# Down products of four batches in one go, one batch for each column tile

### What does this kernel compute?

```python
x = x + einsum('bct,bcd->bdt', x, weights[condition])   # 64 x 128 x 2048
Bx = einsum('bni,bri->bnr', x, B[adapter_ids])          # down: 2048 -> 16
x = x + einsum('bnr,bor->bno', Bx, A[adapter_ids])      # up: 16 -> 2048
```

### Which lines change?

- Batches go by lots of four. In the down product each of the four column tiles takes one batch, adds all 16 chunks of it in PSUM, and its weights `b_sel` hold the 16 columns twice (32 columns). The total, `spread` and the copy of the partial sums are gone.
- VectorE makes the terms from the 128 x 128 sum in five operations, then copies them by quadrants of 32 partitions, sixteen copies for a lot, into one `v_terms` for each batch. The order of the terms is changed to match.
- `finish` writes its result over `y_sb` (now eight slots, four of them sharing memory with `a_terms`), and the store reads it there; ScalarE's copy waits for the store of eight batches earlier.
- TensorE puts one down product behind the first bank of a lot, and one up product behind each batch. After the last mix, four batches are finished by banks instead of two.
- In the prologue GpSimd and ScalarE share the copies of the terms of `A`, GpSimd builds no `spread`, the small weights are loaded before `down_b`, ScalarE's first copy comes early, and eleven matmuls of a constant run on TensorE before the first mix.

```diff
-V_TERM = [1, 1, 1, 2, 2, 2, 3, 3]
-A_TERM = [1, 2, 3, 1, 2, 3, 1, 2]
+V_TERM = [1, 2, 1, 2, 1, 2, 3, 3]
+A_TERM = [1, 1, 2, 2, 3, 3, 1, 2]
...
+    LOT = 4
...
-    SLOTS = 4
...
-    LEAD = SLOTS + 2
-    WHOLE = N - 2
+    X_SLOTS = 4
+    Y_SLOTS = 2 * LOT
+    LOTS = N // LOT
+    BODIES = N // Y_SLOTS
+    LEAD = Y_SLOTS
+    WHOLE = N - LOT
...
+    WARM = 11
...
+            load_w(2)
+            load(2, 2)
+            load_w(3)
+            load(3, 3)
             sp.dma_start(b_all[:, :], down_b.rearrange("p a k r -> p (a k r)")).then_inc(b_loaded, 16)
...
+                for k in range(Y_SLOTS):
+                    load(i * Y_SLOTS + (k + LEAD), k % X_SLOTS)
+                    store(i * Y_SLOTS + k, k)
...
+            def select_b(b, t, lots):
+
+                which = pool.value_load(adapter_sb[0:1, bass.ds(b, 1)], min_val=0, max_val=ADAPTERS - 1)
+                wait(pool, part_made, lots)
+                chosen = b_all[:, bass.ds(which * (CHUNKS * R), CHUNKS * R)].rearrange("p (c r) -> p c r", r=R)
+                for half in range(2):
+                    nc.gpsimd.tensor_copy(b_sel[t][:, :, half, :], chosen).then_inc(b_ready, 1)
...
+            def repeat_terms(i):
+                terms = a_terms[:, part_of(i), :, :]
+                pool.wait_ge(first_term, i + 1)
+                nc.gpsimd.tensor_copy(terms[:, :, groups_of[1][2], :], terms[:, :, groups_of[1][0], :])
+                pool.wait_ge(second_term, i + 1)
+                nc.gpsimd.tensor_copy(terms[:, :, groups_of[2][2], :], terms[:, :, groups_of[2][0], :]
+                                      ).then_inc(terms_pool, 1)
...
             first_w(0)
             first_w(1)
...
+            first_w(2)
+            repeat_terms(0)
+            first_w(3)
+            repeat_terms(1)
...
-            def down(b, k, p, side):
-
-                pe.wait_ge(y_kept, GROUPS * (b + 1))
-                pe.wait_ge(b_ready, b + 1)
-                if side == 0:
-                    wait(pe, v_step, 3 * p - 1)
-                cols = slice(side * D, (side + 1) * D)
-                for q in range(CHUNKS // TILES):
-                    for t in range(TILES):
-                        c = q * TILES + t
-                        last = nc.tensor.matmul(part_cols[Q * t:Q * t + R, cols], b_sel[side][:, c * R:(c + 1) * R],
-                                                y_sb[k][:, c * D:(c + 1) * D], start=(q == 0),
-                                                stop=(q == CHUNKS // TILES - 1), tile_position=(0, Q * t))
-                if side == 1:
-                    last.then_inc(part_made, 1)
-
-            def total(p):
-
-                pe.wait_ge(part_kept, p + 1)
-                nc.tensor.matmul(v_cols, spread[:, :, :].rearrange("p j r -> p (j r)"), part_sb[:, :],
-                                 start=True, stop=True).then_inc(v_made, 1)
...
+            def down(lot, half):
+
+                pe.wait_ge(y_kept, QUARTERS * LOT * (lot + 1))
+                pe.wait_ge(b_ready, 2 * LOT * (lot + 1))
+                wait(pe, v_step, STEPS * lot - 2)
+                for c in range(CHUNKS):
+                    for t in range(LOT):
+                        last = nc.tensor.matmul(part[Q * t:Q * (t + 1), :],
+                                                b_sel[t][:, c, :, :].rearrange("p h r -> p (h r)"),
+                                                y_sb[half * LOT + t][:, c * D:(c + 1) * D], start=(c == 0),
+                                                stop=(c == CHUNKS - 1), tile_position=(0, Q * t))
+                last.then_inc(part_made, 1)
...
+            def lot_step(lot, half, landed):
+
+                before = half * LOT
+                for t in range(LOT):
+                    b = lot * LOT + t
+                    for q in range(QUARTERS):
+                        mix(b, before + t, q, landed)
+                        if t == 0 and q == 0:
+                            down(lot - 1, 1 - half)
+                    up(b - LOT, t)
+
+            pe.wait_ge(warm_set, 1)
+            for _ in range(WARM):
+                nc.tensor.matmul(up_ps[:, 0:BANK], warm[:, 0:P], warm[:, :], start=True, stop=True)
             pe.wait_ge(built, 4)
...
+            down(LOTS - 1, 1)
+            for t in range(LOT):
+                up_by_bank(WHOLE + t, t)
...
+            def split_v(lot):
+
+                first = STEPS * lot
+                dve.wait_ge(part_made, lot + 1)
+                nc.vector.tensor_copy(v_one[:, :], part).then_inc(v_step, 1)
+                dve.wait_ge(v_step, first + 1)
+                nc.vector.tensor_tensor(v_rest[:, :], part, v_one[:, :], ALU.subtract).then_inc(v_step, 1)
+                nc.vector.scalar_tensor_tensor(out=v_pair[:, :], in0=v_one[:, :], scalar=minus_odd[:, 0:1],
+                                               in1=part, op0=ALU.mult, op1=ALU.add).then_inc(v_step, 1)
+                dve.wait_ge(v_step, first + 3)
+                nc.vector.tensor_copy(v_two[:, :], v_rest[:, :]).then_inc(v_step, 1)
+                dve.wait_ge(v_step, first + 4)
+                nc.vector.tensor_tensor(v_three[:, :], v_rest[:, :], v_two[:, :], ALU.subtract).then_inc(v_step, 1)
+                dve.wait_ge(v_step, first + 5)
+                for t in range(LOT):
+                    own = slice(Q * t, Q * (t + 1))
+                    for quad in range(LOT):
+                        terms = v_pair if quad < 3 else v_three
+                        last = nc.vector.tensor_copy(v_terms[t][Q * quad:Q * (quad + 1), :], terms[own, :])
+                    last.then_inc(v_ready, 1)
...
-                nc.vector.tensor_tensor(z_sb[k], y_sb[k][:, :], up_ps[:, :], ALU.add).then_inc(z_done, 1)
+                nc.vector.tensor_tensor(y_sb[k], y_sb[k], up_ps[:, :], ALU.add).then_inc(z_done, 1)
...
+            def lot_rest(b, k, lot, which):
                 pick_a(which[0], 0)
                 pick_a(which[1], 1)
+                split_v(lot)
+                finish(b - 4, (k - 4) % Y_SLOTS)
+                pick_a(which[2], 0)
+                finish(b - 3, (k - 3) % Y_SLOTS)
+                pick_a(which[3], 1)
+                finish(b - 2, (k - 2) % Y_SLOTS)
...
+            for t in range(LOT):
+                finish_by_bank(WHOLE + t, (WHOLE + t) % Y_SLOTS)
+                if t < 2:
+                    pick_a(last[t + 2], t)
```

More of the change, by code:

```diff
@@ L87, in sem @@
             return ctx.enter_context(nc.semaphore(name))
-        x_sb = [sb(f"x_sb{s}", [C, T]) for s in range(SLOTS)]
-        y_sb = [sb(f"y_sb{s}", [P, CHUNKS * D]) for s in range(SLOTS)]
+        x_sb = [sb(f"x_sb{s}", [C, T]) for s in range(X_SLOTS)]
+        y_all = sb("y_all", [P, Y_SLOTS, T])
+        y_sb = [y_all[:, s, :] for s in range(Y_SLOTS)]
+        a_terms = (y_all[:, LOT:Y_SLOTS, :].rearrange("p s n -> p (s n)").bitcast(BF16)
+                   .rearrange("p (m j r) -> p m j r", j=TERMS, r=R))
         cond_sb = sb("cond_sb", [1, N], I32)
@@ L93, in cond_mix_adapter_kernel @@
         w_all = sb("w_all", [C, S * D])
-        w_first = [sb(f"w_first{b}", [C, D]) for b in range(SLOTS)]
+        w_first = [sb(f"w_first{b}", [C, D]) for b in range(LOT)]
         b_all = sb("b_all", [P, ADAPTERS * CHUNKS * R])
@@ L107, in cond_mix_adapter_kernel @@
         ident_bf = sb("ident_bf", [P, P], BF16)
[L108 to L115, removed]
+        minus_odd = sb("minus_odd", [P, 1])
+        warm = sb("warm", [P, BANK], BF16)
+        act_first = sb("act_first", [P, 1], BF16)
+        v_one = sb("v_one", [P, D], BF16)
+        v_rest = sb("v_rest", [P, D])
+        v_two = sb("v_two", [P, D], BF16)
+        v_pair = sb("v_pair", [P, D], BF16)
+        v_three = sb("v_three", [P, D], BF16)
+        v_terms = [sb(f"v_terms{t}", [P, D], BF16) for t in range(LOT)]
         y_ps = [ctx.enter_context(nc.psum_tensor(f"y_ps{i}", [P, BANK], F32)) for i in range(Y_BANKS)]
@@ L161, in cond_mix_adapter_kernel, with part_of, banks_before, load @@
         block = ctx.enter_context(nc.Block())
-        LOT = ADAPTERS * CHUNKS // PARTS
-        def lot(part):
-            return slice(part * LOT, (part + 1) * LOT)
+        HALF_A = ADAPTERS * CHUNKS // PARTS
+        def part_of(i):
+            return slice(i * HALF_A, (i + 1) * HALF_A)
+        def banks_before(b):
+            return WHOLE + (b - WHOLE) * QUARTERS
+        groups_of = {term: [j for j in range(TERMS) if A_TERM[j] == term] for term in (1, 2, 3)}
+        a_flat = a_stack[:, :, :].rearrange("p a n -> p (a n)")
         @block.sync
         def _(sp):
-            def load(b, slot):
-                wait(sp, y_made, GROUPS * (b - SLOTS + 1))
-                sp.dma_start(x_sb[slot][:, :], x[b, :, :]).then_inc(x_loaded[slot], 16)
+            def load(b, s):
+                wait(sp, y_made, QUARTERS * (b - X_SLOTS + 1))
+                sp.dma_start(x_sb[s][:, :], x[b, :, :]).then_inc(x_loaded[s], 16)
             def load_w(b):
@@ L178, in load_w, with load_a, store @@
```

(243 more changed lines are left out.)

128 lines of the change are left out of this document (35 added, 93 removed).

### What does the profiler show before the change?

One profiled execution on the slowest core, in us unless ns is written; L12 is line 12 of the kernel. 1 busy time (PEld: TensorE's weight loads), 2 busy tenths in 40 slices (PEclk: granted clock), 3 DMA queues, 4 the chain that ended last, 5 costly groups with the idle time before them and its releaser, 6 DMA issues.

```text
span 401.6 us, 14000 instructions
## 1 busy us (share of the span) xinstructions
PE 383.1 (95%) x5312; PEld 368.7 (92%) x5312; DVE 271.4 (68%) x319; ACT 161.2 (40%) x268; POOL 69.8 (17%) x150
## 2 busy tenths in 40 slices
PE   3898999999999999999999999999999999999973
PEld 3898999999999999999999999999999999999963
DVE  1966766766667676666676766667667666676774
ACT  1755434334444343344434334444343444433420
POOL 1710212111121211112122111122121101221100
PEclk9999999999999999999999999999999999999995
DMA  7984999999999999999999999999999999999546
GB/s 229 405 337 157 344 355 354 362 378 359 374 357 364 366 348 375 359 369 366 352 374 356 362 357 370 371 361 373 351 365 353 367 350 382 352 370 348 233 194 225
DMA packets 20606, 137.77 MB, mean 343 GB/s; under 512 B 2292, under 2 KB 2804, under 8 KB 4340
## 3 DMA queue, kind: packets, MB, share of 16 engines
q1 hardware_dynamic: 20596, 137.64, 91.6%
HBM read 70.52 MB, written 67.11 MB: 343 GB/s over the span
## 4 chain that ended last, share of the span: by engine, by line
PE 91%; DVE 2%; POOL 2%; DMA 1%; issue 1%; SPq 1%; ACT 0%; POOLq 0%; DVEq 0%
PE y_ps L297 58%; PE v_ps L312 14%; PE up_ps L325 14%; PE v_ps L321 3%; POOL spread L266 1%; DMA w_first<-in_mix_w 1%; PE up_ps L354 1%; DVE a_terms L568 1%; DVE a_sel L512 0%; ACT a_stack L435 0%; POOL w_sel L241 0%; POOLq L233 0%; DMA cond_sb<-in_condition 0%; SPq L176 0%; DVEq L82 0%
## 5 line engine op out<-in xcount | busy, mean ns | idle before, releaser
L297 PE MATMUL y_ps<-w_sel,x_sb 128*128 128x128 f32 x2048 | 259.9, 281 | 7.3 <-POOL w_sel L241 7.2
L297 PEld LDWEIGHTS y_ps<-w_sel,x_sb 128*128 128x128 f32 x2048 | 244.7, 194 | 15.7 <-issue 13.1
L424 ACT COPY y_sb<-y_ps 128x512 f32<-128x512 f32 x256 | 150.1, 586 | 222.9 <-PE y_ps L297 222.9
L517 DVE TENSOR_TENSOR a_terms<-y_sb,up_ps 128x2048 f32<-128x2048 f32 x62 | 141.9, 2288 | 80.2 <-PE up_ps L325 80.2
L325 PE MATMUL up_ps<-v_terms,a_sel 128*128 128x128 bf16 x1024 | 69.2, 222 | 4.9 <-DVE v_terms L504 2.3
L325 PEld LDWEIGHTS up_ps<-v_terms,a_sel 128*128 128x128 bf16 x1024 | 63.3, 99 | 6.3 <-issue 3.0
L235 POOL COPY b_sel<-b_all 128x256 f32 x64 | 25.7, 401 | 242.8 <-PE v_ps L312 230.5
L312 PE MATMUL v_ps<-y_sb,b_sel 128*16 128x128 f32 x2048 | 62.1, 273 | 0.0
L312 PEld LDWEIGHTS v_ps<-y_sb,b_sel 128*16 128x16 f32 x2048 | 53.1, 97 | 3.8
L512 DVE COPY a_sel<-a_stack 128x2048 bf16 x64 | 45.2, 708 | 0.6 <-ACT a_stack L435 0.6
L229 POOL TENSOR_TENSOR w_sel<-w_all,ident 128x128 f32<-128x128 f32 x60 | 34.8, 580 | 58.4 <-PE y_ps L297 47.6
(11 more groups left out here) (28 smaller groups left out, 31.5 us busy)
## 6 DMA issues: line engine op xcount, KB each, us to landing
x_sb<-in_x SPq DMA_DIRECT2D x63, 1024.0 KB, 8.6
out_z<-a_terms SPq DMA_DIRECT2D x62, 1024.0 KB, 6.2
out_z<-a_terms SPq DMA_DIRECT2D x8, 256.0 KB, 3.0
a_all<-in_up_a SPq DMA_DIRECT2D x2, 512.0 KB, 6.6
b_all<-in_down_b SPq DMA_DIRECT2D x1, 1024.0 KB, 10.6
w_all<-in_mix_w SPq DMA_DIRECT2D x1, 1024.0 KB, 15.0
x_sb<-in_x SPq DMA_DIRECT2D x1, 768.0 KB, 4.1
w_first<-in_mix_w SPq DMA_DIRECT2D x4, 64.0 KB, 7.2
```

Source lines behind the costliest of these rows:

```text
L297: last = nc.tensor.matmul(y_ps[bank_of[n]][:, j * D:(j + 1) * D], x_sb[k][:, c * P:(c + 1) * P], w_sel[k % 2][:, :], start=True, stop=True)
L424: nc.scalar.copy(y_sb[k][:, g * BANK:(g + 1) * BANK], y_ps[bank_of[k * GROUPS + g]][:, :]).then_inc(y_kept, 1)
L517: nc.vector.tensor_tensor(z_sb[k], y_sb[k][:, :], up_ps[:, :], ALU.add).then_inc(z_done, 1)
```

### How long did it take before?

| | |
|---|---|
| median of 3 executions | 403.61 us (403.01 to 403.72) |
| profiled execution | 403.31 us, of which the span of the trace 401.6 us |
| TensorE matmuls busy | 383.1 us (95%) |
| VectorE busy | 271.4 us (68%) |
| ScalarE busy | 161.2 us (40%) |
| GpSimd busy | 69.8 us (17%) |
| DMA | 137.77 MB, 343 GB/s over the span |
| chain that ended last | TensorE 91%: mix 58%, down 14%, up 14%, total 3% |

### Did it help?

The kernel now needs 2.6% more time.

The changed kernel takes 413.96 us (median of 4, 413.10 to 415.27) against 403.67 us: 1.026 times as long, 95% interval 1.023 to 1.029. It is 10.3 us slower, where 10 us less were forecast. The profiled execution spans 412.1 us, against 401.6 us.

What follows compares the result with a forecast made beforehand. TensorE was taken to bound the kernel at 403.67 us; steady stretch -15, start -5 and end +8 gave -12 us, with 2 us allowed for DMA: 393.5 us predicted, range 386 to 402.

Steps and rivals of the forecast that it cites:

- the steady stretch: From 39.33 us to the end of the last whole product: fifteen four-batch steps take 332 us instead of 347, 15 us less.
- the end: After the last mix: four batches instead of two finished by banks, and a longer down product, about 8 us back.
- the start: Prologue sheds GpSimd's chain, a down product, a total and two up products before the first step: about 5 us earlier.
- dropping the total: TensorE's steady stretch: 0.43 us removed per pair; with one down product for four batches, these take about 22.1 us.
- VectorE's split and sixteen copies: In each lot, VectorE's split and sixteen quadrant copies were estimated to fit behind three quarters of mixing.
- The rival that the forecast feared most: DMA queues sustain only about 359 GB/s: lots stay at 23.1 us, 15 us lost, about 407 us; slower got 0.10.
- the 2 us set aside for the DMA limit: Lots ask 380 GB/s, perhaps 370 GB/s is all there is; buffers absorb most, 2 us allowed for it.

### Why was the prediction wrong?

The main cause: on VectorE all sixteen quadrant copies of a lot stand ahead of the finish of its first batch, and TensorE can't start the second up product before that finish has emptied PSUM. With the copies for two of the four batches put behind the finishes, and nothing else changed, the kernel took 394.2 us in place of 414.0 us, a lot took 21.91 us in place of 23.33 us, and TensorE's idle time in the steady stretch went from 18.9 us in 346 to none in the 240 us from 100 to 340. Moving the copies also shortened VectorE's register reads and took some copies out of GpSimd's way, but these two can't make up 19.7 us: without any read in the lots the kernel gained 4.7 us, with half of GpSimd's copies of B 3.4 us. What makes the change slower than the kernel before, in all: the steady stretch is 5.4 us longer instead of some 15 us shorter, the end is 8.8 us longer, the start 3.7 us earlier.

- **That dropping the total (the matmul that added the partial sums) would shorten four batches from 23.1 to 22.1 us held as far as TensorE goes.** The down product of a lot took 3.67 us, against 3.74 us forecast, and with the waits gone the lot took 21.91 us. The step is off by 0.2 us.
- **That VectorE's split and sixteen copies fit behind three quarters of mixing one batch was the step that failed.** That time is 2.7 us. In a lot of the steady stretch, at 207 us, the split took 1.7 us and the copies 3.8 us, together 5.5 us. The first batch's four copies just fit, as the kernel with copies moved shows; what the forecast didn't ask was what stands behind the other twelve. It is the finish, and up product and finish take turns on one PSUM tile. From the end of the down product, split, copies and finish take 8.1 us with nothing late, while TensorE has 7.2 us until it needs that PSUM again. So about 1 us of each lot is lost even where nothing else is late: with two of VectorE's four register reads put behind a finish, the first up product waited for nothing and a lot still took 22.97 us.
- **The forecast put no price on a copy.** A copy took 181 ns at the least, and the copies of `v_pair` 246 ns on average. Taking a quarter of the partitions didn't make them a quarter as long: a cast from fp32 of 128 partitions by 128 took 230 ns beside them.
- **GpSimd's doubled copies of B were left out of the forecast.** The 134 copies that ran while GpSimd was idle took 181 to 192 ns, 187 ns on average; the 122 that ran beside an instruction of GpSimd took 290 ns on average and up to 483 ns. At the end, with GpSimd idle, the sixteen copies of the last lot ran from 393.04 to 396.27 us, 3.2 us, against 3.8 us in that lot of the steady stretch. With one copy of B in place of two, the copies of `v_pair` fell from 246 to 224 ns and the time by about 3 us, to 410.6 us. The Trainium skill, in "SBUF — State Buffer", section "SBUF: two separate sides", describes a port pair for which GpSimd and a VectorE instruction in a two-port mode, or with two inputs in SBUF, take an exclusive lock for the whole instruction. The trace agrees in so far as no copy was long with GpSimd idle; no run here shows in which mode the copies ran.
- **The four register reads in a row were overlooked.** At the start of a lot VectorE's sequencer reads the four adapter numbers, ahead of a finish and of the split. The reads took a median of 1.19 us each, against 0.30 us before, 6 us in a row where some 4 us were free before the up product that the finish waits for had ended. In every other lot that made the terms of the first batch late, by 0.9 us. They add to the loss, but they don't carry it: with no reads in the lots the kernel still took 409.2 us, and with the copies moved and the reads left alone no up product of a steady lot waited.
- **The end was forecast well:** 8 us longer, against 8.8 us measured. Four batches are finished one after another, each 2.5 us on VectorE with a round trip to TensorE between them, and the sixteen copies stand ahead of the first.
- **The start was forecast 5 us earlier and came 3.7 us earlier.**
- **The rival that the forecast feared most, a DMA limit near 359 GB/s, was false.** With the copies moved, 383 GB/s were sustained over 240 us, and the steady stretch was 15.4 us shorter than before, as the sum had it. That this kernel's 394.2 us lies so near the forecast of 393.5 us is in part luck: the 2 us set aside for the DMA limit were not needed there, and made up for a start that gained 2.7 us and not 5. The forecast's sum was right for another order of VectorE's instructions.

What stays open: why a register read takes 0.3 us at one place and 1.2 us at another, and a wait of 2.5 us that TensorE has once, inside the down product of the first pass of its loop (at 63.2 us), and that the trace puts down to nothing. It is part of the 18.9 us, and it stayed with the copies moved, at 1.7 us.

### What carries over to other kernels?

When a change takes work from the engine that sets the pace and gives some to a slack one, lay out one period of the slack engine in its program order, with each instruction's duration from the profile, and find the first result that the pacing engine waits for; total busy time (VectorE: 69%) says nothing about it. Work that is needed later, such as the terms of later batches, goes behind what frees a shared PSUM tile: here eight copies in another place were worth 19.7 us. Price many small copies by their count, at the duration of one in a trace, and not by the share of the partitions that they cover: here one of 32 partitions took 181 ns at the least.

### What was not expected of the hardware?

The same register read from SBUF on VectorE's sequencer took a median of 1.19 us in the changed kernel, 0.30 us in the kernel before, and 0.41 us when only VectorE's copies were moved. In all these kernels the shortest were 0.30 us. With two of the four reads of a lot moved, the median of 0.32 us hides two kinds: in the steady lots every read that stood behind the finish took 0.30 to 0.32 us, and every read left at the start of the lot 0.8 to 1.6 us. So in that kernel the length went with the place of the read in the program. What sets it there no run here shows. The DMA share of the steady stretch doesn't tell: it was 0.95 in the kernel before and 0.90 in the changed one.
